# Where a one-core kernel does its transposes and the dense products of its two batch halves

## What was changed

Both halves' dense parts are computed in front of the streams: a weight block of W_top1 is loaded and split once and used for both halves (three ring blocks for each of the eight steps, where each half had two of its own). Half 1's result is stored in DRAM by a new pair of copies and is loaded again for the tail. The dense part leaves the cosine blocks, and the four steps of the tail's first product that stood among those blocks go in front of them.

The transposes of stream n+1 move: those of the real part stand in the middle of stream n's last product, those of the imaginary part in the middle of stream n+1's first. Stream 0 of half 0 is transposed in front of the dense part; stream 0 of half 1 is transposed where it was, as its input is not there earlier. ScalarE's and VectorE's splits move with them. GpSimd makes 16 low parts in front of half 1's attention where it made 8. One output-and-input exchange of that attention's buffers in each stream comes earlier in the load queue, one piece of VectorE's score work moves in front of the streams, and ScalarE's lookahead at an encoder step's start goes from 3 blocks to 6.

```diff
 TensorE
-            def streams(half):
-                with pe.Fori(0, N) as n:
...
-                    for c in range(2):
-                        pe.wait_ge(at_loaded[c], n * 16 + (half * (16 * N) + 16))
-                        banks(1 - c, (g1, g0)[c])
-                        for k in range(KD):
-                            turn(1 - c, k, [at_in[c][:, b, k * P:(k + 1) * P] for b in range(BT)])
...
+            def stream(half, n):
...
+                if n == 0 and half:
+                    turn_att(half, n, 0, g1)
+                    turn_att(half, n, 1, g0)
+                banks(1, g1 + 4)
+                product(weight_stationary, 1, 0, True, True, cn[0], steps=early)
+                if n:
+                    turn_att(half, n, 1, g0)
+                product(weight_stationary, 1, 0, True, True, cn[0], steps=late)
...
+                product(act_stationary, 0, 4, False, True, steps=early)
+                if n < N - 1:
+                    turn_att(half, n + 1, 0, g1 + 16)
+                product(act_stationary, 0, 4, False, True, steps=late)
...
+            def dense_step(k):
+                jw, x0, x1 = (3 * k + 1) % RING, 3 * k % RING, (3 * k + 2) % RING
...
+                for half, jx in ((0, x0), (1, x1)):
+                    pe.wait_ge(lo_done, LOWS_E1 + RING + 2 * k + half + 1)
+                    for b in range(4):
+                        last = three(bank(1 - half, b), w_hi[:, jw, b * P:(b + 1) * P], w_lo[:, jw, b * P:(b + 1) * P],
+                                     w_hi[:, jx, :], w_lo[:, jx, :], k == 0, k == DK - 1)
+                    last.then_inc(chunk_used, 1 + half)
...
             def first_dense():
-                banks(1, f1)
+                turn_att(0, 0, 0, f1)
+                turn_att(0, 0, 1, f0)
+                banks(1, f1 + 4)
+                banks(0, f0 + 4)
                 for k in range(DK):
-                    dense_step(0, k)
+                    dense_step(k)
...
             def cosines(e0, e1):
                 banks(1, e1 + 4)
-                for k in range(AHEAD_DENSE):
-                    dense_step(1, k)
+                product(weight_stationary, 1, 4, True, False, tail_chunk(0), False)
...
-                    if AHEAD_DENSE + i < DK:
-                        dense_step(1, AHEAD_DENSE + i)
-                    elif TAIL_AT <= i < TAIL_AT + KD:
...
 ScalarE
-            AHEAD = 3
+            AHEAD = 6
...
 VectorE, a stream
+                if not turned_:
+                    turned_low(half, n, 1)
...
                 for b in range(BT):
                     dve.tensor_tensor(rstage[:, 0, b, :], rstage[:, 0, b, :], bank(1, b), ALU.subtract)\
                         .then_inc(bank_free[1], 1)
+                if not last:
+                    turned_low(half, n + 1, 0)
...
 SyncE, loads of a stream of half 0
+                if n:
+                    swap_v(3 * n - 1)
                 mix_quads(0, n, (1,))
                 if n:
                     store_ri(0, n - 1)
-                    swap_v(3 * n - 1)
...
 GpSimd
-            for q in range(DK // 2):
-                for j in (1, 3):
-                    low(RAW_MIX0 + DENSE_AT[0] + q * RING + j, j, w_hi[:, j, :], w_lo[:, j, :])
+            for k in range(DK):
+                for i in (3 * k, 3 * k + 2):
+                    j = i % RING
+                    low(RAW_MIX0 + i, j, w_hi[:, j, :], w_lo[:, j, :])
```

More of the change, by code:

```diff
@@ L66 @@
 STREAMS = N * 4 * KD
-RAW_MIX = STREAMS + 2 * DK
-STREAM_AT, DENSE_AT = (2 * DK, RAW_MIX), (0, RAW_MIX + STREAMS)
+JOINT = 3 * DK
+STREAM_AT = (JOINT, JOINT + STREAMS)
 RAW_MIX0 = STEPS * RAW_STEP
 USE_MIX0 = STEPS * USE_STEP
-TAIL0 = HALVES * RAW_MIX
+TAIL0 = JOINT + HALVES * STREAMS
 LOWS_E0 = 2 * RAW_STEP
@@ L83 @@
 R_AHEAD = {2: range(0, 6), 3: range(6, 8)}
-SET0_MIX, SET1_MIX = 12 * N, 16 * N + 4
-STREAM_SET1 = (4, SET1_MIX)
-SET0_ALL, SET1_ALL = HALVES * SET0_MIX + 36, HALVES * SET1_MIX + 28
+SET0_MIX, SET1_MIX = 12 * N, 16 * N
+STREAM_SET0, STREAM_SET1 = (4, 4 + SET0_MIX), (4, 4 + SET1_MIX)
+SET0_ALL, SET1_ALL = 4 + HALVES * SET0_MIX + 36, 4 + HALVES * SET1_MIX + 28
 UNITS = 2 * BT
@@ L534, in mix_quads, with dense_quads @@
                         reload(n * 16 + (RAW_MIX0 + STREAM_AT[half] + 4 * q + j), j, src,
[L535 to L543, removed]
+                               LOWS_E1 + RING + HALVES * DK)
+            def dense_quads(first, last):
+                for i in range(first * RING, last * RING):
+                    k, kind = i // 3, i % 3
+                    src = top1[k + KD + DK] if kind == 1 else xs[kind // 2, k + DK]
+                    made = sum(m % 3 != 1 for m in range(i - RING + 1))
+                    reload(RAW_MIX0 + i, i % RING, src, LOWS_E1 + RING + made)
             def tail_quad(q):
@@ L564, in store_ri @@
                 sp.dma_start(ri[half, n, 0].rearrange("b p d -> p b d"), rstage[:, 0, :, :]).then_inc(ri_stored[0], 16)
-                sp.wait_ge(bank_free[0], n * 12 + (4 * STEPS * SET0_STEP + half * SET0_MIX + 4 + 12))
+                sp.wait_ge(bank_free[0], n * 12 + (4 * STEPS * SET0_STEP + STREAM_SET0[half] + 4 + 12))
                 sp.dma_start(ri[half, n, 1].rearrange("b p d -> p b d"), rstage[:, 1, :, :]).then_inc(ri_stored[1], 16)
@@ L613, in top_load, with top_keep @@
                     sp.dma_start(top_part[half][:, k, :], top_scratch[half, k]).then_inc(top_loaded, 16)
+            def top_keep():
+                sp.wait_ge(bank_free[0], 4 * STEPS * SET0_STEP + 4 + 8)
+                for k in range(4):
+                    sp.dma_start(top_scratch[1, k], top_part[1][:, k, :]).then_inc(top_kept, 16)
             def mix_stream(n):
+                if n:
+                    swap_v(3 * n - 1)
                 mix_quads(0, n, (1,))
@@ L618, in mix_stream @@
                     store_ri(0, n - 1)
-                    swap_v(3 * n - 1)
                 mix_quads(0, n, (2,))
+                if n == 0:
+                    top_keep()
                 if n < N - 1:
@@ L642, in mix_stream @@
                     own_v(1)
-            dense_quads(0, 0, 1)
+            dense_quads(0, 1)
             LAST_UNITS = 16 * (STEPS - 1) * UNITS_STEP
@@ L649, in _ @@
             item_qk(2, 0, 2, BT, back=2)
-            dense_quads(0, 1, 2)
+            dense_quads(1, 2)
             for b in range(BT):
@@ L655, in _ @@
             late_v(1)
-            dense_quads(0, 2, 4)
+            dense_quads(2, 4)
+            mix_qk(1, 0)
+            dense_quads(4, JOINT // RING)
             top_load(0)
-            mix_qk(1, 0)
+            top_load(1)
             mix_quads(0, 0, (0,))
@@ L690, in _ @@
             mix_quads(1, N - 1, (2, 3))
-            dense_quads(1, 0, 1)
             store_ri(1, N - 1)
+            tail_quad(0)
             for c in range(2):
@@ L905, in _ @@
             stream(N - 1, True)
-            dense = RAW_MIX0 + DENSE_AT[1]
             def block_sum(g):
@@ L938, in _ @@
             pool.wait_ge(strength_loaded, 16 * N)
-            def dense_low(k):
-                j = (2 * k + 1) % RING
-                low(dense + 2 * k + 1, j, w_hi[:, j, :], w_lo[:, j, :])
-            for k in range(AHEAD_DENSE):
-                dense_low(k)
             block_sum(0)
-            at = AHEAD_DENSE
             for g in range(BLOCKS):
                 block_strength(g)
[L949 to L952, removed]
                 if g + 1 < BLOCKS:
@@ L1151, in _, with dense_highs @@
             encoder_step(3, (2, 3), True)
[L1153 to L1160, removed]
+            def dense_highs(first, last):
+                for i in range(first, last):
+                    j = i % RING
+                    lo = (late_lo[TOP1_AT + KD + i // 3], j) if i % 3 == 1 else None
+                    high(RAW_MIX0 + i, USE_MIX0 + i, j, w_hi[:, j, :], lo=lo)
+            dense_highs(0, RING)
             act.wait_ge(bank_free[0], STEPS * (4 * SET0_STEP) + 4)
@@ L1163, in _, with turned_high, stream_high @@
             act.dma_start(prow, post_row.broadcast_to([P, OUT])).then_inc(rows_loaded, 16)
+            def turned_high(half, n, c):
+                for k in range(KD):
+                    act.wait_ge(turned, n * 8 + (f0 + half * (8 * N) + 4 * c + k + 1))
+                    high_part(a_hi[:, 8 * c + k, :], 1 - c, k, None)
+            def stream_high(half, n, i):
+                q, j = i // RING, i % RING
+                at = WO_AT + i if q < 2 else n * 8 + (INT_AT + i - 8)
+                high(n * 16 + (RAW_MIX0 + STREAM_AT[half] + i), n * 16 + (USE_MIX0 + STREAM_AT[half] + i), j, w_hi[:, j, :],
+                     lo=(late_lo[at], j))
             def stream(half, n, tile=None, units=False, last=False):
-                cn = n * 16 + (RAW_MIX0 + STREAM_AT[half])
                 un = n * 16 + (USE_MIX0 + STREAM_AT[half])
@@ L1171, in stream_highs @@
                     for j in range(RING):
-                        at = WO_AT + 4 * q + j if q < 2 else n * 8 + (INT_AT + 4 * (q - 2) + j)
```

(155 more changed lines are left out.)

22 lines of the change are left out of this document (6 added, 16 removed).

## What the kernel has to compute

```python
# per stream n: attention outputs of all heads, two products behind them
attn_r = out_r @ Wo_r.T + bo_r
attn_i = out_i @ Wo_i.T + bo_i
R = einsum('bnd,ned->bne', attn_r, int_Wr) - einsum('bnd,ned->bne', attn_i, int_Wi)
I = einsum('bnd,ned->bne', attn_r, int_Wi) + einsum('bnd,ned->bne', attn_i, int_Wr)
...  # cosine weights of R and I, sums over streams, norm, z = post layer
h = concatenate([z, r_x], axis=1)            # r_x: 1024 x 2048
h = maximum(h @ W_top1 + b_top1, 0.0)        # W_top1: 2560 x 512; the part r_x @ W_top1[512:] is "dense"
```

## Where the time went without the edit

| what | value |
|---|---|
| time, median of 3 (range) | 3085.3 us (3082.65 to 3089.57) |
| profiled execution: time, span | 3083.11 us, 3081.3 us |
| TensorE busy, share of the span | 2905.7 us, 94% |
| GpSimd (POOL) busy | 1436.7 us, 47% |
| VectorE (DVE) busy | 1418.8 us, 46% |
| ScalarE (ACT) busy | 942.8 us, 31% |
| mean granted TensorE clock, share of full speed | 0.977 |
| moved by DMA, mean rate | 641.34 MB, 208 GB/s |
| chain that ended last, by engine | TensorE 64%, GpSimd 12%, DMA 8%, VectorE 5% |

### Profiler output for the unedited kernel

How to read it: one execution, slowest core, us unless ns; L and a number is a source line. 1 busy time by engine, 2 the same in 40 slices (tenths; PEclk the granted TensorE clock), 3 DMA queues, 4 the chain that set the end, 5 groups by cost and what they waited for, 6 DMA issues and landing times.

```text
span 3081.3 us, 36425 instructions
## 1 busy us (share of the span) xinstructions
PE 2905.7 (94%) x12768; PEld 2360.1 (77%) x12768; DVE 1418.8 (46%) x1658; ACT 942.8 (31%) x1526; POOL 1436.7 (47%) x1350
## 2 busy tenths in 40 slices
PE   8999999999999999999989999988999799988998
PEld 6888887788888777888877788866777577775676
DVE  0131021104012167551226655887999686766515
ACT  3244311325320223431032433003333333434224
POOL 7555513654533404737120663726889444434200
PEclk9999999999999999999999999999999899999999
DMA  8777746877764777676486778768776755544131
GB/s 263 242 230 237 235 164 201 283 234 228 244 193 166 249 230 249 197 238 193 152 273 215 240 225 254 243 213 284 254 253 206 231 181 173 180 151 138 48 98 39
DMA packets 439522, 641.34 MB, mean 208 GB/s; under 512 B 42049, under 2 KB 168001, under 8 KB 438850
## 3 DMA queue, kind: packets, MB, share of 16 engines
q1 hardware_dynamic: 322784, 421.63, 44.0%
q10 hardware_dynamic: 110594, 201.31, 19.6%
q0 software_dynamic: 5984, 16.32, 1.8%
HBM read 458.19 MB, written 180.92 MB: 207 GB/s over the span
## 4 chain that ended last, share of the span: by engine, by line
PE 64%; POOL 12%; DMA 8%; issue 6%; DVE 5%; SPq 2%; ACT 2%; ACTq 1%; POOLq 0%; DVEq 0%
PE ps L1401 20%; PE ps L1403 20%; PE ps L1402 20%; POOL pv L808 3%; POOL pv L812 3%; DMA raw<-enc_w 3%; DVE prod L1751 1%; DMA qk<-qkv_scratch 1%; DMA w_lo<-enc_lo_scratch 1%; POOL w_lo L732 1%; DVE dots L1755 1%; POOL strength L838 1%; DMA raw<-xs 1%; DMA w_lo<-late_lo_scratch 1%; PE ps L1608 1%
## 5 line engine op out<-in xcount | busy, mean ns | idle before, releaser
L981 ACT ACTIVATE w_hi<-raw 128x512 fp32r<-128x512 f32 x764 | 475.2, 630 | 1395.2 <-PE ps L1403 1123.5
L1401 PE MATMUL ps<-a_hi,w_hi 128*128 128x512 f32 x1520 | 611.8, 402 | 56.2 <-DVE a_lo L1715 21.9
L1401 PE MATMUL ps<-w_hi,a_hi 128*128 128x512 f32 x1568 | 616.8, 393 | 41.3 <-POOL w_lo L732 15.3
L732 POOL TENSOR_TENSOR w_lo<-raw,w_hi 128x512 fp32r<-128x512 f32 x304 | 394.9, 1301 | 475.8 <-ACT w_hi L981 475.4
L1402 PE MATMUL ps<-w_lo,a_hi 128*128 128x512 f32 x1568 | 613.3, 391 | 0.0
L1403 PE MATMUL ps<-w_hi,a_lo 128*128 128x512 f32 x1568 | 612.8, 391 | 0.0
L1403 PE MATMUL ps<-a_hi,w_lo 128*128 128x512 f32 x1520 | 601.5, 396 | 0.0
L1402 PE MATMUL ps<-a_lo,w_hi 128*128 128x512 f32 x1520 | 601.2, 396 | 0.0
L1401 PEld LDWEIGHTS ps<-a_hi,w_hi 128*128 128x128 f32 x1520 | 291.3, 192 | 124.8 <-issue 40.1
L1401 PEld LDWEIGHTS ps<-w_hi,a_hi 128*128 128x128 f32 x1568 | 296.0, 189 | 114.3 <-issue 27.5
L808 POOL TENSOR_TENSOR pv<-sm,vv 128x512 f32<-128x512 f32 x128 | 153.9, 1202 | 422.2 <-DVE sm L1847 341.1
(11 more groups left out here) (178 smaller groups left out, 3313.0 us busy)
## 6 DMA issues: line engine op xcount, KB each, us to landing
raw<-enc_w SPq DMA_DIRECT2D x560, 256.0 KB, 3.5
enc_lo_scratch<-w_lo SPq DMA_DIRECT2D x288, 256.0 KB, 3.5
w_lo<-enc_lo_scratch ACTq DMA_DIRECT2D x288, 256.0 KB, 3.4
qkv_scratch<-stage ACTq DMA_DIRECT2D x192, 256.0 KB, 2.5
w_lo<-late_lo_scratch ACTq DMA_DIRECT2D x168, 256.0 KB, 3.2
qk<-qkv_scratch SPq DMA_DIRECT2D x156, 256.0 KB, 5.4
raw<-xs SPq DMA_DIRECT2D x80, 256.0 KB, 3.7
late_lo_scratch<-pre_lo SPq DMA_DIRECT2D x64, 256.0 KB, 3.5
```

Source lines behind the costliest of these rows:

```text
L732: pool.tensor_tensor(lo, raw[:, j, 0:width], hi.bitcast(F32), ALU.subtract)\
L981: act.activation(dst, raw[:, j, 0:width], ACT.Identity).then_inc(hi_done, 1)
L1401: pe.matmul(out, lh, rh, start=start, stop=False)
```

## On the chip

The edit hardly moved the run time (+0.40%).

| | before | after |
|---|---|---|
| time, median (range), 5 runs each | 3085.64 us (3082.65 to 3089.57) | 3099.96 us (3091.45 to 3101.22) |
| ratio to before, 95% interval | | 1.0040 [1.0025, 1.0055] |
| profiled execution: time, span | 3083.11 us, 3081.3 us | 3096.74 us, 3095.0 us |
| TensorE, VectorE, GpSimd busy | 2905.7, 1418.8, 1436.7 us | 2909.3, 1417.9, 1429.2 us |

The change made the kernel slower by 0.4%, where 40 us less had been forecast. The engines are busy as long as before, within 1%; their work stands elsewhere.

What follows compares the result with a forecast made beforehand. The prediction took TensorE to be held at stream borders by the banks' readout and the split of transposed data. Half 0's end 4, half 1's borders 22 and cosine stage 14 sum to 40 us less: 3045 us, range 3018 to 3076.

Steps and rivals of the forecast that it cites:

- Half 1's three borders should give nearly all of it, 3 x 7.5 = 22 us: Half 1's stream borders: other matmuls fill the 7.5 us each border takes beyond its transposes, saving 22 us.
- four streams can shrink by about 20 us at most: Half 0's streams: VectorE, busy 71.4 of a stream's 77.5 us, limits the saving to about 20 us.
- 32 blocks instead of 24 need about 15 us more: Joint dense part in front: 22 us of added TensorE matmuls lengthen that stage by only about 15 us.
- Half 0 then ends about 4 us earlier: End of half 0, after its shorter streams and longer front: about 4 us earlier, the only gain carried there.
- The wait of 21.8 us in front of half 1: Half 1's start: already waits 21.8 us for its attention, which GpSimd begins only behind the dense part.
- I count 14 us: Cosine stage: 22 us of dense matmuls leave, but the blocks' back and forth with VectorE remains, saving 14 us.
- The rival named in the prediction: Half 1's attention 15 to 20 us later, its borders giving half, cosine blocks chain-bound: about 3092 us; chance of slower 0.08.

## Looking back

### Why the prediction was wrong

The forecast was 40 us less; the measurement was 14 us more (3099.96 against 3085.64 us).

The main cause: the transposes went into the products, but what waits for them went along. ScalarE reads the second group out in the middle of a stream's first product, and in its program order the 2 MB load of the next stream's input stands there too, in front of the loads of the second product's low weight parts. They had 5 us until TensorE needed them where they had had a product of 11, and landed 12 us after their issue. TensorE waited 9.7, 10.0, 11.7 and 7.5 us for them at the four borders where such a load is issued, and 1.1 and 3.9 us, for ScalarE's high weight parts, at the two others, where there is no next input to load. That it was the queue and not DMA engines that were busy for all is shown by loads of the same size that SyncE issued at the same time on its own queue: they landed in 6 to 8 us. The runs show the price: with that load issued one product later the parts landed in 6 us instead of 12 and the ratio to the kernel before fell from 1.0040 to 0.9999; with the transposes put back at the streams' borders it was 1.0007. The Trainium skill, page "DMA: Bandwidth & Descriptors", section "Queues, rings and completion order", says that each DMA engine consumes the descriptors of a ring in their order, and that ScalarE has one ring on each engine; the landing times, 12 us behind the 2 MB and 6 us without them, agree with it.

With that load out of the way the kernel is only level with the kernel before; the rest of the 40 us did not come, for the reasons below.

Step by step:

- "Half 1's three borders should give nearly all of it, 3 x 7.5 = 22 us", 7.5 us being what a border took beyond its transposes. Half 1 became 1.2 us longer. The step counted what TensorE would no longer wait for, and not what ScalarE issues between the two groups of transposes. The size was off as well: the 7.5 us were read at half 0's first border, where TensorE waited 4.12 us for a readout. Half 1's own borders took 7.6, 8.9 and 8.9 us before the change, 14 us beyond their transposes and not 22. The first of them in the kernel before:

```profile
2517.37 1.91 PE L1426 MATMUL ps<-ident,at_in 128*128 128x128 f32 x16
2519.69 1.97 PE L1426 MATMUL ps<-ident,at_in 128*128 128x128 f32 x16 [0.41 <-ACT rstage L1204]
2524.93 0.79 PE L1401 MATMUL ps<-a_hi,w_hi 128*128 128x512 f32 x1 [3.28 <-DVE a_lo L1715]
```

With the load issued one product later half 1 gave 8 us against before, and 15 us stood in waits of 4 to 6 us for weights that ScalarE prepares only after a chain of magnitudes through GpSimd. Issuing that chain later as well took these waits away and gave 23.6 us of waits for VectorE in their place, so in that order the 15 us were not to be had.
- Half 0's "four streams can shrink by about 20 us at most", as VectorE is busy 71.4 of a stream's 77.5 us. The streams became 10 us longer. The bound was on the right engine but read as room: a share of 92% does not leave the remaining 8% where they are needed. VectorE's splits stand behind score blocks (its part of the attention) of 14 us in program order, where a product takes 11. With the load issued later, half 0 was only 4 us shorter than in the changed kernel; with that and three quarters of the score products left out it was 19 us shorter again. Even then it was 3 us shorter than the kernel before with the same cut, so a free VectorE would not have made the 20 either: part of the 7.5 us counted for each border was waiting caused by VectorE itself, which the cut took from the old borders as well (the streams fell from 79.8 and 78.9 to 75.8 and 75.6 us).
- In front of the streams "32 blocks instead of 24 need about 15 us more", as loads seemed to bound that stage. It cost 22.4 us, the whole TensorE time of 96 matmuls at 0.23 us. TensorE's idle time in the stage stayed: 23.5 us before (55.7 less 32.2 busy) and 22.4 after (78.1 less 55.8). A busy share well below 1 was taken for room that the added work would fill.
- "Half 0 then ends about 4 us earlier" (the two terms before it, 20 less 15, give 5), and half 1 starts so much earlier. Both came 36 us later. The wait of 21.8 us in front of half 1 was carried unchanged, and this held (21.6, with the other runs between 21.5 and 21.9, although half 0's end moved by more than 40 us among them), but not for the reason given, that half 1 waits for its attention. Before the change VectorE's part of it ended 4.6 us behind half 0's last matmul, after it 8 us ahead, and the wait was the same. After the change the last outputs are stored only behind the store of half 0's last result, at 2462.1 us, and their load is issued at 2470.3. Read so, the wait is a chain of stores and a load that starts at half 0's end; no run was made to shorten it.
- In the cosine blocks "I count 14 us". They gave 27: 21 us of TensorE's busy time (138.3 to 117.2) and 6 us of its idle time (16.7 to 10.3), as much as it had waited for those matmuls' weights (3.1, 2.0 and 1.1 us). The 60 us read for this stage, with TensorE busy 59.3, lie behind the dense matmuls and show none of these waits. The blocks' back and forth hid nothing.

Front and cosine blocks together are about -5 us in the trace, and the run with the joint dense part and the transposes back at the borders was at 1.0007 [0.9993, 1.0021], so that half of the change is neutral. The rival named in the prediction, that half 1's attention starts later and holds it, is not what happened: GpSimd ended its part 14 us before half 0's last matmul (2445 against 2460 us), where the kernel before had 5 us between them. That the measured time lies near the 3092 us of that rival is chance: the cosine blocks, which it takes to be bound by their own chain, gave 27 us.

What stays open: how many of half 1's 15 us could be had by splitting ScalarE's chain of magnitudes rather than moving it, and whether half 1 would start sooner with its last attention outputs stored ahead of half 0's last result. Neither was tried.

### What to carry to other kernels

When work moves on one engine, list everything that stands behind it in the program order of the engines that read its result, above all DMA issues on the same queue: it moves too, and its consumer does not. A large load in front of small urgent ones in one queue holds them back: here 2 MB in front of 256 KB loads made 12 us of 6. An engine at 92% of a stage has no room to lend when its pieces are longer than the gaps they must fit into. And a price read at one border is checked at the others before it is multiplied.

### What the runs showed of the hardware

GpSimd's largest group of additions became shorter when VectorE did less. The same operation of the same shape in half 0's part, with the next stream's load issued later, and then with three quarters of VectorE's score products left out too (columns: operation, count, busy us, mean ns, idle before):

```profile
L817 POOL TENSOR_TENSOR pv<-pv 128x256 f32<-128x256 f32 x93 | 93.0, 1000 | 7.3
```

```profile
L817 POOL TENSOR_TENSOR pv<-pv 128x256 f32<-128x256 f32 x92 | 71.0, 772 | 7.2
```

In the kernel before it went from 1125 to 858 ns by the same cut. The Trainium skill, "GPSIMD Engine Reference", section "1. Specifications", says that GpSimd's interfaces to SBUF are shared with VectorE, with contention from VectorE instructions that have two SBUF inputs, as the cut products have; both pairs agree. Not every operation of GpSimd did so: one of its smaller additions (128x128) took 581 ns on average in the first of these two runs and 647 in the second. VectorE's own product took 1.23 us in some places and 2.05 in others within one score block; what GpSimd did beside each was not compared.
